# Layer 0 attention: the softmax row is scaled on ScalarE in the step of its exponential

## The diff under test

In layer 0 `normalise` on VectorE is left with the reciprocal alone, of tile n in the step of tile n, where it had been of tile n-1. The scaling is a `Copy` with a per-row scale on ScalarE, behind `probs_hi` of tile n-2. On VectorE `early` now stands behind `probs_lo`. Layer 1 keeps its order.

```diff
+            def normalise(n, s):
+                S = A[0]
+                act.wait_ge(S["rowinv"], made(n))
+                act.activation(probs0[:, s % 2, :], probs0[:, s % 2, :], ACT.Copy, scale=rowinv[:, s % 4:s % 4 + 1])\
+                   .then_inc(S["probs"], 1)
+
...
                     if (current and s >= 2) or (prev and s < 2):
                         probs_hi(layer, i, n - 2, s)
+                    if layer == 0 and current:
+                        normalise(n, s)
...
             def normalise(layer, n, s):
...
                 dve.wait_ge(S["exp"], made(n, 2))
                 dve.reciprocal(rowinv[:, col], rowsum[:, col]).then_inc(S["rowinv"], 1)
+                if layer == 0:
+
+                    return
...
                         row_shift(layer, n, s)
-                        if layer == 0 and (more or s < HALF):
-                            early(i, s)
-                    if (current and s >= 1) or (prev and s < 1):
+                    if layer == 1 and ((current and s >= 1) or (prev and s < 1)):
                         normalise(layer, n - 1, s - 1)
+                    if layer == 0 and current:
+                        normalise(layer, n, s)
                     if (current and s >= 2) or (prev and s < 2):
                         probs_lo(layer, n - 2, s)
+                    if layer == 0 and current and (more or s < HALF):
+                        early(i, s)
```

More of the change, by code:

```diff
@@ L1293, in normalise @@
                 S = A[layer]
-                probs = probs0 if layer == 0 else probs1
+                probs = probs1
                 col = slice(s % 4, s % 4 + 1)
```

## The computation

```python
q = _rmsnorm(q, q_norm_w)
k = _rmsnorm(k, k_norm_w)
scores = jnp.einsum('bhqd,bhkd->bhqk', q, k) * scale
scores = scores + attention_mask[:, :, :, :kv_len]
probs = jax.nn.softmax(scores.astype(jnp.float32), axis=-1).astype(q.dtype)
out = jnp.einsum('bhqk,bhkd->bhqd', probs, v)
...
return out @ Wo.T
```

## Baseline

| what | value |
|---|---|
| median of 3 | 1337.63 us (1328.84 to 1340.24) |
| the profiled execution's own time | 1336.25 us |
| span of the profile | 1334.5 us |
| mean granted TensorE clock | 0.944 |
| busy over the span: PE, DVE, ACT, POOL | 1158.9 us (87%), 895.1 (67%), 625.8 (47%), 235.0 (18%) |
| busy from 60 to 610 us (550 us of layer 0): PE, DVE, ACT | 499.80, 422.27, 354.00 us |
| granted clock in that stretch | 0.97 |

### Profiler output for the unedited kernel

The page is one execution under the profiler, slowest core; times in us unless marked ns, Lnnn a source line. Parts: engine busy times, 40 slices in busy tenths (PEclk is TensorE's granted clock), DMA queues, the critical chain, the costliest instruction groups (busy, mean ns, idle before and its releaser), DMA issues.

```text
span 1334.5 us, 19024 instructions
## 1 busy us (share of the span) xinstructions
PE 1158.9 (87%) x6196; PEld 953.1 (71%) x6196; DVE 895.1 (67%) x1816; ACT 625.8 (47%) x1717; POOL 235.0 (18%) x194
## 2 busy tenths in 40 slices
PE   3779898998989898998777868899999999777998
PEld 2668777777768777786566747778788888556786
DVE  4367777778777777776557883466566666666663
ACT  3356666766666566764322122354454544532100
POOL 3132232313132232301000030010120110103000
PEclk9789999999999999998978988899999999978999
DMA  5021121202121121101221010002010010121000
GB/s 181 1 71 56 48 64 55 71 28 75 39 71 55 47 63 55 47 33 64 66 79 42 0 36 1 13 30 70 25 36 6 24 29 1 54 69 64 1 0 32
DMA packets 27816, 60.09 MB, mean 45 GB/s; under 512 B 3922, under 2 KB 6995, under 8 KB 27764
## 3 DMA queue, kind: packets, MB, share of 16 engines
q1 hardware_dynamic: 27060, 58.88, 14.0%
q10 hardware_dynamic: 704, 0.53, 0.1%
HBM read 51.01 MB, written 8.39 MB: 45 GB/s over the span
## 4 chain that ended last, share of the span: by engine, by line
PE 44%; issue 30%; DVE 9%; POOL 8%; ACT 6%; DMA 2%; POOLq 0%; ACTq 0%; DVEq 0%; SPq 0%
PE psum L216 13%; PE psum L217 12%; PE psum L218 12%; POOL pairs L321 6%; DVE pairs L221 4%; PE psum L705 3%; POOL small L345 2%; ACT pairs L1041 2%; PE psum L892 1%; ACT plain L1029 1%; POOL pairs L668 1%; DMA plain<-w_w 1%; ACT plain L422 1%; DMA plain<-x_in 1%; ACT plain L1065 1%
## 5 line engine op out<-in xcount | busy, mean ns | idle before, releaser
L216 PE MATMUL psum<-pairs 128*128 128x512 f32 (+7 forms) x1584 | 601.8, 380 | 15.4 <-DVE pairs L221 6.7
L217 PE MATMUL psum<-pairs 128*128 128x512 f32 (+7 forms) x1584 | 573.8, 362 | 0.0
L218 PE MATMUL psum<-pairs 128*128 128x512 f32 (+7 forms) x1584 | 571.9, 361 | 0.0
L221 DVE TENSOR_TENSOR pairs<-psum,pairs 128x512 fp32r<-128x512 f32 (+4 forms) x480 | 280.3, 613 | 272.5 <-ACT pairs L1041 190.5
L216 PEld LDWEIGHTS psum<-pairs 128*128 128x128 f32 (+2 forms) x1584 | 301.0, 190 | 68.5 <-issue 14.6
L218 PEld LDWEIGHTS psum<-pairs 128*128 128x128 f32 (+2 forms) x1584 | 299.4, 189 | 48.5
L217 PEld LDWEIGHTS psum<-pairs 128*128 128x128 f32 (+2 forms) x1584 | 300.9, 190 | 38.2
L321 POOL TENSOR_TENSOR pairs<-plain,pairs 128x512 fp32r<-128x512 f32 (+2 forms) x120 | 161.5, 1351 | 514.8 <-ACT pairs L315 514.8
L705 PE MATMUL psum<-ident,plain 128*128 128x128 f32 x896 | 141.1, 287 | 64.3 <-DVE plain L1300 42.1
L1029 ACT ACTIVATE plain<-plain,small 128x512 f32<-128x512 f32 x128 | 92.4, 722 | 191.4 <-DVE small L1288 191.4
L705 PEld LDWEIGHTS psum<-ident,plain 128*128 128x128 f32 x896 | 106.7, 145 | 101.2 <-DVE plain L1300 65.1
(11 more groups left out here) (100 smaller groups left out, 808.1 us busy)
## 6 DMA issues: line engine op xcount, KB each, us to landing
plain<-w SPq DMA_DIRECT2D x80, 256.0 KB, 2.6
w_scratch<-plain SPq DMA_DIRECT2D x14, 512.0 KB, 3.0
plain<-w_scratch SPq DMA_DIRECT2D x14, 512.0 KB, 3.5
plain<-w_w SPq DMA_DIRECT2D x14, 512.0 KB, 4.5
plain<-w_qkv SPq DMA_DIRECT2D x24, 192.0 KB, 2.3
plain<-ffn_w SPq DMA_DIRECT2D x14, 256.0 KB, 2.8
plain<-w_o SPq DMA_DIRECT2D x16, 192.0 KB, 2.7
plain<-ctxT SPq DMA_DIRECT2D x4, 512.0 KB, 6.8
```

The lines of the kernel that those rows point to most:

```text
L216: pe.matmul(o, a[0], b[0], start=first, stop=False)
L217: pe.matmul(o, a[0], b[1], start=False, stop=False)
L218: return pe.matmul(o, a[1], b[0], start=False, stop=last)
L221: return dve.tensor_tensor(pr[1], src, pr[0].bitcast(F32), ALU.subtract)
```

## Measured

The kernel now needs 9.2% more time.

The changed kernel takes 1458.43 us (median of 4, 1457.95 to 1459.16) against 1337.32 us before: 1.0917 times as long, 95% interval 1.0868 to 1.0967. It is 121 us slower.

A forecast was written before the change was run, and what follows sets the result against it. VectorE's list, with the answers it needs from ScalarE, was taken to pace layer 0's 128 steps. Terms -70, +112, -20 (making +20), +25 and -12 us summed to about +33 us: 1370 us, range 1328 to 1402.

The forecast's parts named there:

- the work of early filled this gap and now cannot: together about -20 us: VectorE's wait for the high part falls 0.77 to about 0.3 us in plain steps, not in three of eight: -20 us.
- TensorE is not the pace: Layer 0: TensorE is busiest but VectorE's list sets the pace, so TensorE's 34.9 us idling for rows counts only -12 us.
- +25 us: ScalarE's scaling, ahead of the projections' high parts, lengthens some 60 VectorE waits by up to 0.6 us each.
- +112 us: VectorE's added wait for the exponential in its own step, 0.85 to 0.9 us in each of 128 steps.
- -70 us of the removed scaling: Scaling leaves VectorE's list in layer 0: 0.49 us undisturbed, some 0.57 with GpSimd's disturbance, about -70 us.
- transposes get their rows earlier: TensorE's transposes get scaled rows a step earlier and its 34.9 us idling goes, counted as -12 us.
- The way to the other side: Late rows pace layer 0 through TensorE; most of 34.9 us returns, about 1310 us; chance 0.17 for faster by over 1%.

## Looking back

### Why the prediction was wrong

The prediction had the direction and the stage right: slower, in layer 0. It said +33 us in 1328 to 1402 us, and the kernel lost 121 us. The main cause is two places in lists that engines work through in order, about half of the loss each: putting the first back gave 58 us, and moving the second to the end of its step as well gave the rest.

**First, the normalising of q was moved behind the low part of the probabilities, and TensorE waits for it.** `early` is VectorE's work of normalising q and k, with one low part of the transposed q. It normalises q in the second and third of eight steps, and TensorE transposes that q in the same steps. With nothing changed but that `early` stands behind the low part, the kernel before goes from 1337.57 to 1406.81 us, +69 us; with `early` put back ahead in the changed kernel it goes from 1458.43 to 1400.49 us, -58 us. With k alone moved the time is 0.9958 times that of before, so it is the part with q. With `early` alone moved TensorE waited 52.9 us longer for the normalised q (65.7 us, 12.8 before) and was busy 20.5 us longer for the same matmuls; together that is 73 us, in a layer that grew by 68 us. Not tried is how much of the 69 us would come from VectorE's gap that q no longer fills, had TensorE not needed q; for k that was nothing. TensorE's idle time for q over the layer rose from 12.8 to 108.2 us in the changed kernel. The step of the prediction that failed is "the work of early filled this gap and now cannot: together about -20 us": the move was priced only as VectorE's lost filling, within the change of its wait for the high part, and the engine that reads the result was not asked. The wait for the high part did fall, by 10.8 us. What the term left out is that "TensorE is not the pace" describes the list before. A wait of 4.67 us makes the scores late, VectorE then waits for scores (24.0 us, 1.8 before), and TensorE is in the loop.

**Second, ScalarE's scaling stands ahead of results that VectorE waits for in the same step.** The prediction named this and gave it +25 us. Measured, it is about 66 us with `early` ahead: with the scaling there the kernel takes 1.0451 times the time of before, and with the same 128 scalings at the end of ScalarE's step 0.9954 times, and (1.0451 - 0.9954) x 1337.6 us is 66 us. The term was mis-sized, and the two runs show where. One scaling takes 0.71 us, not the estimated 0.65. VectorE's direct waits for what stands behind it differ by 73.1 - 24.6 = 48.5 us between these two runs, not 25, and the high part of the attention output, not counted, is 12.7 us of it. The wait for the high part of the probabilities falls by a further 21.1 us. And ScalarE's squares for the norm of q stand behind the scaling too: TensorE waits 49.8 us for q with the scaling ahead of them and 20.2 us with it behind. This term, like the first, had left out what TensorE reads.

**The order with the wait for the own exponential costs nearly nothing.** The prediction set +112 us against the -70 us of the removed scaling and -20 us of the shorter wait for the high part, +22 in sum. Measured, with the scaling on VectorE in the own step and `early` ahead, the kernel takes 1341.36 us, 0.3% over before. Its VectorE waits 97.6 us for the exponential and 23.0 us for the high part, together 18.6 us more than the 102.0 us before, while its scaling is still on VectorE. In the same order the scaled row is out a step earlier, and TensorE no longer waits the 40.4 us for it; the two were not parted.

VectorE's books over the layer, from the first to the last shift (us; L1079 is ScalarE's high part of the transposed q and k, and "others" are GpSimd's roots and one wait for an output row):

| VectorE | before | after | change | forecast |
|---|---|---|---|---|
| busy | 442.5 | 382.5 | -60.0 | -70 |
| waits for the exponential of the own step | 0 | 149.3 | +149.3 | +112 |
| waits for the high part of the probabilities | 102.0 | 91.2 | -10.8 | -20 |
| waits for ScalarE's part of projections and output (L1076, L1071, L1057, L1079) | 27.1 | 61.8 | +34.7 | +25 |
| waits for scores | 1.8 | 24.0 | +22.2 | 0 |
| others | 10.5 | 1.1 | -9.4 | 0 |
| transposes get their rows earlier | | | | -12 |
| sum | | | +126.0 | +35 (rounded terms; the text had +33) |

The layer grew by 121.0 us, so the books close to 5 us, which lie in gaps that the list of waits leaves out or counts with busy time. The books say in which waits the time lies, not what caused them: the largest line, +149.3 us, points to the own exponential, but in the run with the scaling last in ScalarE's step such a wait stood at 117.5 us in a kernel that was no slower than before. It fell from 149.3 to 109.5 us when `early` was put back ahead, so part of it is the late q.

**The way to the other side** was that the late rows set the pace through TensorE, and that removing them brings most of 34.9 us back. The waits did go, but TensorE waited 30.0 us for low parts instead (0.2 before) beside the 108.2 us for q: both this way and the range left out that TensorE could be made to wait for something else. With only k moved the kernel was 0.4% faster, and TensorE waited less for the scaled row (18.5 us for 26.7, from 100 to 550 us); that this is the reason was argued, not tried.

### What to carry to other kernels

When an operation moves in an in-order list, ask for each result behind it, and for its own, which engine reads it and how long after; what it fills or frees on its own engine is only one part. A wait on a chain on which the engine waits a little later anyway can be nearly free, however large its line is in the list of waits (97.6 us of it in a kernel 0.3% slower), but work put ahead of results that another engine takes in the same step can be paid in most of its length (about 66 us for 128 scalings of 0.71 us). When work goes to an engine that is less busy, try it at the end of that engine's step, if its own reader comes later: with the row due in the step in which it was made, TensorE waited 58.3 us for it in a stretch of 450 us.

### What was not expected of the hardware

TensorE's clock made the late q dearer. Over the layer the mean granted clock fell from 0.96 to 0.91, and TensorE's busy time for nearly the same matmuls (2872 and 2874 in the records) rose from 531.89 to 564.10 us. Behind the idle 4.67 us the four transposes took 1.11 us, elsewhere 0.60, and the 128x512 matmul 0.78 us, elsewhere 0.39; further on in the same stretch they were back at 0.40. Behind the idle 2.01 us of the next wait the four transposes took 0.66 us. So after the idle 4.67 us the engine ran at the lower of its two levels, 1.2 GHz, and then again at 2.4 GHz. The Trainium skill, "TensorE: Matmul & The Clock Gate", section "HAM oscillation — how this bites in real kernels", says that when TensorE waits between bursts of matmuls its clock can be throttled again, so that the next burst starts slow; this trace agrees, with the numbers above. How much of the 121 us it makes was not taken apart, as no run had the waits without the clock.

ScalarE's `Copy` of 128x512 fp32 with a scale per row took 0.71 us where VectorE's scaling took 0.49 us undisturbed, and up to 1.33 us where GpSimd worked beside it (at 77.78 us of the kernel before).
